# Graph transformer blocks on one core: places and order lists of the last rounds

### What does this kernel compute?

```python
nx = ln(x); q, k, v = heads(nx @ wq + bq), heads(nx @ wk + bk), heads(nx @ wv + bv)
attn = softmax(q @ k.T / sqrt(32) + where(adj > 0, 0.1 * adj * adj, -inf))
x1 = x + (attn @ v) @ wo + bo
x = x1 + gelu(ln2(x1) @ w1 + b1) @ w2 + b2
for k in range(2):
    q, kk = x @ Wq[k].T + bq[k], x @ Wk[k].T + bk[k]
    attn = softmax(where(adj == 0, -1e10, q @ kk.T / sqrt(128)))
    x = layer_norm(x + (attn @ x) @ Wc[k].T, ln_g[k], ln_b[k])
```

### Which lines change?

The round loop runs as before up to round 31; all the rounds after it are replaced by one list for each engine, `..._END`, whose entries are counted back from the end (-1 is group 31). Layer 1 of groups 29, 30 and 31 works in places that belonged to attention: xT_h and xT_l, the first 2048 columns of area (the attention scores), sN_h and sN_l, and PSUM banks 0 and 1. The last two groups have x3 in xhatN and xhat. The waits on shared places are restated for these groups. TensorE's waits for banks in the last rounds are written out for each entry; they are cut here to a few.

```diff
+TENSOR_END = [...
+              "M.up7-2", "M.down5-2", "C0.PV-3", "M.down6-2", "M.down7-2", "C1.S-4", "A.wo-1",
+              "C1.xW-4", "C0.q-2", "C0.k-2", "C1.PT-4", "M.up0-1", "C1.PV-4", "M.up1-1", "C0.S-2",
+              "M.up2-1", "M.down0-1", "C0.xW-2", "M.up3-1", "M.down1-1", "C1.q-3", "C1.k-3",
+              "M.up4-1", "C0.PT-2", "M.down2-1", "M.up5-1", "C1.S-3", "M.down3-1", "M.up6-1",
+              "C1.xW-3", "M.up7-1", "M.down4-1", "C0.PV-2", "M.down5-1", "M.down6-1", "M.down7-1",
+              "C1.PT-3", "C1.PV-3", "C0.q-1", "C0.k-1", "C0.S-1", "C0.xW-1", "C1.k-2", "C0.PT-1",
+              "C0.PV-1", "C1.q-2", "C1.S-2", "C1.xW-2", "C1.PT-2", "C1.PV-2", "C1.k-1", "C1.q-1",
+              "C1.xW-1", "C1.S-1", "C1.PT-1", "C1.PV-1"]
+SCALAR_END = [...
+VECTOR_END = [...
+GPSIMD_END = ["C1.cWb-4", "C0.rs-3", "C1.rs-4", "M.lo1-1", "C1.af-4", "M.lo3-1", "A.x1b-1",
+              "M.lo5-1", "C0.af-3", "M.lo7-1", "C1.cWb-3", "C0.rs-2", "C0.af-2", "C1.rs-3",
+              "C1.af-3", "C0.rs-1", "C1.cWb-2", "C0.af-1", "C1.rs-2", "C1.cWb-1", "C1.af-2",
+              "C1.rs-1", "C1.af-1"]
+SYNC_END = ["M.ldC-2", "C1.xT-4", "A.oT-1", "C0.xT-2", "M.mT-1", "C1.xT-3", "C1.sto-4", "M.ldC-1",
+            "C0.xT-1", "C1.xT-2", "C1.sto-3", "C1.xT-1", "C1.sto-2", "C1.sto-1"]
...
+        LATE = NG - 3
+        x3_late = (xhatN, xhat)
+        shared = dict(cT_h=cT_h, cT_l=cT_l, cq=cq[:, :], ck=ck[:, :], cW=cW, sC_h=sC_h, sC_l=sC_l, bank=6)
+        own = dict(cT_h=xT_h, cT_l=xT_l, cq=area[:, 0:512], ck=area[:, 512:1024],
+                   cW=area[:, 1024:2048].rearrange("p (b d) -> p b d", b=B), sC_h=sN_h, sC_l=sN_l, bank=0)
...
+        def late(l, g):
+
+            return l == 1 and number(g) >= LATE
+
+        def places(l, g):
+            return own if late(l, g) else shared
+
+        def x3_of(g):
+            return x3_late[number(g) - NG + 2] if number(g) >= NG - 2 else x3[:, :, :]
...
+        def need_used(eng, signals, g, l, per=1, first=()):
+
+            n = number(g)
+            if l == 0 and n >= 2:
+                eng.wait_ge(signals[1], min(n - 1, LATE) * per)
+            if l == 0 and n - 2 >= LATE:
+                eng.wait_ge(signals[0], n * per)
+            if l == 1 and n < LATE:
+                eng.wait_ge(signals[0], min(n + 2, NG) * per)
+            if l == 1 and n == LATE:
+                for signal, count in first:
+                    eng.wait_ge(signal, count)
+            if l == 1 and n > LATE:
+                eng.wait_ge(signals[1], n * per)
...
-            aheads = [int(entry[-2:]) for entry in order]
-
-            for n in range(-max(aheads), NG - min(aheads)):
-                iteration(n // 2, n % 2)
+        def run(order, order_end, iteration):
+
+            ahead = max(int(entry[-2:]) for entry in order)
+            for n in range(-ahead, NG):
+                iteration(order, n // 2, n % 2)
+            iteration(order_end, NG // 2, NG % 2)
...
                     elif stage == "C0" and what == "af":
-                        need(pool, st_out, g, 16, 0)
-                        affine(g, 0, x3[:, :, :], xh3[:, :, :])
+                        if number(g) == NG - 2:
+                            pool.wait_ge(a_xT, NG)
+                            pool.wait_ge(d_xT, NG)
+                        elif number(g) == NG - 1:
+                            pool.wait_ge(a_mT, NG)
+                            pool.wait_ge(d_mT, NG)
+                        else:
+                            need(pool, st_out, g, 16, 0)
+                        affine(g, 0, x3_of(g), xh3[:, :, :])
...
+                    elif at == ("C1.q", -3):
+                        pe.wait_ge(d_x1, NG)
...
+                    elif at == ("C1.k", -2):
+                        pe.wait_ge(d_cy[1], NG - 2)
```

More of the change, by code:

```diff
@@ L341, in turn, with iteration @@
                                        src_l.rearrange("p c b d -> p (c b d)")).then_inc(m_done, 16)
-            def iteration(it, odd):
-                for stage, what, g in steps(SYNC, it, odd):
+            def iteration(order, it, odd):
+                for stage, what, g in steps(order, it, odd):
                     if what == "xT" and stage == "N":
@@ L359, in iteration @@
                         l = int(stage[1])
-                        need_apart(sp, t_cW[1 - l], g, 1, -1 if l == 0 else 2)
-                        turn(g, cT_h, cT_l, sC_h, sC_l, a_cT[l], d_cT[l], m_cT[l])
+                        p = places(l, g)
+                        need_used(sp, t_cW, g, l, first=[(used, NG) for used in (*t_qk, *t_v)])
+                        apart(sp)
+                        turn(g, p["cT_h"], p["cT_l"], p["sC_h"], p["sC_l"], a_cT[l], d_cT[l], m_cT[l])
                     elif stage == "N":
@@ L390, in iteration @@
                         need_apart(sp, p_c[1], g, 1, 1)
-                        sp.dma_start(rows(out_dram, g), x3[:, :, :]).then_inc(st_out, 16)
+                        sp.dma_start(rows(out_dram, g), x3_of(g)).then_inc(st_out, 16)
             weights()
-            run(sp, SYNC, iteration)
+            run(SYNC, SYNC_END, iteration)
             sp.wait_ge(st_out, 16 * NG)
@@ L449, in _, with iteration @@
             NORMS = {"N": 0, "A": 1, "C0": 2, "C1": 3}
-            def iteration(it, odd):
-                for stage, what, g in steps(GPSIMD, it, odd):
+            def iteration(order, it, odd):
+                for stage, what, g in steps(order, it, odd):
                     if what == "rs":
@@ L475, in _ @@
             pool.wait_ge(prep_dve, PREP_DVE)
-            run(pool, GPSIMD, iteration)
+            run(GPSIMD, GPSIMD_END, iteration)
         @block.scalar
@@ L494, in _, with iteration @@
             act.wait_ge(const_ok, 6)
-            def iteration(it, odd):
-                for stage, what, g in steps(SCALAR, it, odd):
+            def iteration(order, it, odd):
+                for stage, what, g in steps(order, it, odd):
                     b = int(what[-1]) if what[-1].isdigit() else None
@@ L661, in _, with iteration @@
             dve.wait_ge(const_ok, 6)
-            def iteration(it, odd):
-                for stage, what, g in steps(VECTOR, it, odd):
+            def iteration(order, it, odd):
+                for stage, what, g in steps(order, it, odd):
                     b = int(what[-1]) if what[-1].isdigit() else None
@@ L809, in iteration @@
                             norm(g, 2 + l, rows3, rows3)
-            run(dve, VECTOR, iteration)
+            run(VECTOR, VECTOR_END, iteration)
         @block.tensor
@@ L882, in freed, with iteration @@
                         return
-            def iteration(it, odd):
-                for stage, what, g in steps(TENSOR, it, odd):
+            def iteration(order, it, odd):
+                for stage, what, g in steps(order, it, odd):
                     b = int(what[-1]) if what[-1].isdigit() else None
-                    step = stage + "." + what
+                    step = stage + "." + what if order is TENSOR else None
                     if step == "A.S2":
@@ L974, in iteration @@
                         freed(g, (d_cy[1], 2, 1, 1), (d_cy[0], 1, 1, 1))
+                    at = (stage + "." + what, number(g) - NG) if order is TENSOR_END else None
+                    if at == ("C0.k", -3):
+                        pe.wait_ge(d_cy[1], NG - 4)
+                    elif at == ("A.S2", -1):
+                        pe.wait_ge(d_PT, 4 * NG - 3)
+                    elif at == ("A.AV0", -1):
+                        pe.wait_ge(d_v[0], NG)
+                    elif at == ("M.up4", -2):
+                        pe.wait_ge(a_gelu, 8 * NG - 12)
+                    elif at == ("A.PT1", -1):
+                        pe.wait_ge(d_S, 4 * NG - 1)
+                    elif at == ("M.up5", -2):
+                        pe.wait_ge(a_gelu, 8 * NG - 11)
+                    elif at == ("C0.S", -3):
+                        pe.wait_ge(a_cq[0], NG - 2)
+                    elif at == ("A.S3", -1):
+                        pe.wait_ge(d_PT, 4 * NG - 2)
+                    elif at == ("M.up6", -2):
+                        pe.wait_ge(a_gelu, 8 * NG - 10)
+                    elif at == ("C0.xW", -3):
+                        pe.wait_ge(d_cS[0], NG - 2)
+                        pe.wait_ge(a_ck[0], NG - 2)
+                    elif at == ("A.PT2", -1):
+                        pe.wait_ge(d_S, 4 * NG)
+                    elif at == ("A.AV1", -1):
+                        pe.wait_ge(d_o, 4 * NG - 3)
+                    elif at == ("A.PT3", -1):
+                        pe.wait_ge(d_PT, 4 * NG - 1)
+                    elif at == ("A.AV2", -1):
+                        pe.wait_ge(d_o, 4 * NG - 2)
+                    elif at == ("C0.PT", -3):
+                        pe.wait_ge(a_cW[0], NG - 2)
+                    elif at == ("C1.k", -4):
+                        pe.wait_ge(a_cW[0], NG - 2)
+                    elif at == ("C1.q", -4):
+                        pe.wait_ge(a_cPT[0], NG - 2)
```

(119 more changed lines are left out.)

69 lines of the change are left out of this document (37 added, 32 removed), and 18 rows, old and new, of tables (SCALAR_END, VECTOR_END).

### Where does the old version spend its time?

The page is one execution under the profiler, slowest core; times in us unless marked ns, Lnnn a source line. Parts: engine busy times, 40 slices in busy tenths (PEclk is TensorE's granted clock), DMA queues, the critical chain, the costliest instruction groups (busy, mean ns, idle before and its releaser), DMA issues. The chain is left out here.

```text
span 2178.9 us, 44299 instructions
## 1 busy us (share of the span) xinstructions
PE 1916.5 (88%) x15704; PEld 1380.2 (63%) x15704; DVE 1744.0 (80%) x3397; ACT 1561.1 (72%) x2994; POOL 995.8 (46%) x1304
## 2 busy tenths in 40 slices
PE   4478899999999999999999999999999999998852
PEld 3356566666766666676666667666666666676631
DVE  3567788888888888888888888888988888887632
ACT  2367777777887777778777777788777777787531
POOL 2022334445554444555444445555454444554534
PEclk8688999999999999999999999999999999999986
DMA  3223344443334444333445444334444444333311
GB/s 116 64 62 88 84 97 105 96 102 88 83 79 94 105 98 102 98 76 85 93 93 107 93 107 95 87 83 88 100 100 107 93 107 94 84 84 66 64 34 29
DMA packets 441594, 192.46 MB, mean 88 GB/s; under 512 B 347744, under 2 KB 416352, under 8 KB 441376
## 3 DMA queue, kind: packets, MB, share of 16 engines
q1 hardware_dynamic: 440832, 188.82, 37.8%
q0 software_dynamic: 544, 0.80, 0.2%
HBM read 38.55 MB, written 16.78 MB: 25 GB/s over the span
## 5 line engine op out<-in xcount | busy, mean ns | idle before, releaser
L518 ACT ACTIVATE area<-area,nmax 128x128 f32<-128x128 f32 x1024 | 312.5, 389 | 20.3 <-DVE nmax L719 19.5
L249 PE MATMUL ps<-w_h,hid_h 128*128 128x256 f16 x1024 | 279.8, 273 | 8.4 <-POOL hid_l L256 8.4
L251 PE MATMUL ps<-w_h,hid_l 128*128 128x256 f16 x1024 | 279.3, 273 | 0.0
L250 PE MATMUL ps<-w_l,hid_h 128*128 128x256 f16 x1024 | 279.3, 273 | 0.0
L256 POOL TENSOR_TENSOR hid_l<-area,hid_h 128x512 f16<-128x512 f32 x128 | 151.1, 1181 | 262.5 <-ACT hid_h L542 262.5
L432 POOL TENSOR_TENSOR ve<-mv,eps_cols 128x4 f32<-128x4 f32 x128 | 62.9, 491 | 407.2 <-DVE mv L611 407.1
L512 ACT CAST v_h<-ps 128x512 f16<-128x512 f32 x64 | 37.2, 581 | 256.4 <-PE ps L251 256.4
L439 POOL TENSOR_TENSOR area<-area,cwb_row 128x256 f32<-128x256 f32 x128 | 91.8, 749 | 277.7 <-ACT area L572 277.7
L249 PE MATMUL ps<-rot_h,w_h 128*128 128x512 f16 x512 | 196.6, 384 | 15.9 <-DMA rot_l<-sA_l 12.6
L539 ACT ACTIVATE area<-ps,b_col 128x512 f32<-128x512 f32 x256 | 176.1, 688 | 40.6 <-PE ps L251 37.4
L251 PE MATMUL ps<-rot_h,w_l 128*128 128x512 f16 x512 | 196.2, 383 | 0.0
(11 more groups left out here) (176 smaller groups left out, 6019.0 us busy)
## 6 DMA issues: line engine op xcount, KB each, us to landing
qkS<-qk SPq DMA_DIRECT2D x384, 128.0 KB, 2.4
xin<-in_x SPq DMA_DIRECT2D x32, 512.0 KB, 3.6
adj_in<-in_adj SPq DMA_DIRECT2D x64, 256.0 KB, 2.9
out<-x SPq DMA_DIRECT2D x32, 512.0 KB, 3.8
area<-in_L_gnn_w SPq DMA_DIRECT2D x2, 1024.0 KB, 10.7
rot_h<-sA_h SPq DMA_TRANSPOSE x64, 2.8
rot_l<-sA_l SPq DMA_TRANSPOSE x64, 2.8
cT_h<-sC_h SPq DMA_TRANSPOSE x64, 2.7
```

The costliest lines, as they stand in the source:

```text
L249: pe.matmul(dst, lh, rh, start=start, stop=False, **kw)
L250: pe.matmul(dst, lh, rl, start=False, stop=False, **kw)
L251: return pe.matmul(dst, ll, rh, start=False, stop=stop, **kw)
L518: last = act.activation(sc[:, b % 2, h], sc[:, b % 2, h], ACT.Exp, bias=nmax[:, b, h:h + 1])
```

### What were the times without the change?

| | us |
|---|---|
| median of 3 runs | 2187.46 (2184.44 to 2188.03) |
| the profiled execution's own time | 2180.93 |
| its span in the trace | 2178.9 |
| TensorE busy in the span | 1916.5 (88%) |
| VectorE busy | 1744.0 (80%) |
| ScalarE busy | 1561.1 (72%) |
| GpSimd busy | 995.8 (46%) |
| TensorE busy, 1904 to 1972 us (68 us) | 62.74 |
| TensorE busy, 2108 to 2179 us (71 us) | 25.71 |

### What did the forecast say?

After group 31's MLP no engine is short; a chain through places shared by both graph layers sets the end. Terms 9.7 + 16.7 + 8 = 34 us off 2187.5 give 2153 us, range 2138 to 2168.

### What happened to the run time?

The edit saved 1.7% of the run time.

| | before | after |
|---|---|---|
| median, us | 2187.36 (4 runs, 2184.44 to 2188.03) | 2149.91 (4 runs, 2141.44 to 2153.55) |
| span of the profiled execution, us | 2178.9 | 2151.6 |
| TensorE busy, us | 1916.5 | 1912.3 |
| VectorE busy, us | 1744.0 | 1744.0 |

The ratio is 0.9834, with a 95% interval of 0.9804 to 0.9864: 30 to 43 us less, 37 by the medians. The work is the same; the time is taken out of the gaps of the last rounds.

What follows compares the result with a forecast made beforehand.

Steps and rivals of the forecast that it cites:

- The wait for the last group's transposes: Layer 1 of group 31: with xT_h and xT_l its transpose runs beside group 30, leaving the bank release; 16.7 us off.
- Layer 0's wait for GpSimd: Layer 0's residual of group 31: x3 places apart remove the wait for GpSimd's affine of group 30; 9.7 us off.
- Layer 1 of group 29 beside the MLP: Between the last x2 and layer 0's scores of group 31: the new order takes 8 of 24.8 us off.
- the slower side: Layer 1 pieces between group 31's MLP pieces hold up ScalarE and VectorE; last x2 35 us later, 2193 us; chance 0.04.
- Layer 1 of group 30: From layer 0's residual of group 31 to layer 1's of group 30: 20.05 us, said to stay.
- The tail: From the last residual to the end of the kernel: 15.5 us, said to stay.

Runs made afterwards that it cites:

- run 24: Not a run's number: the kernel before, unchanged, was run 24 times beside the first four experiments; 2183.68 us.
- the first four experiments: Against the kernel before: order alone, 0.9949; order with x3 apart, 0.9893; changed kernel with transposes put back, 0.9925; all places with the lists of before, 0.9968.

### Why the time came out near the prediction, and which steps missed

The forecast was 2153 us with 2138 to 2168 as the range; measured were 2149.91 us against 2187.36 before, ratio 0.9834 (0.9804 to 0.9864). Trace figures here are counted from the last DMAs that stack q and k, which lie ahead of all that was changed; from there the trace after is 33.3 us shorter (217.8 to 184.4).

The main cause of the gain is the order of entries in the in-order queues during the last rounds, together with rows x3 of their own for the last two groups, which part of that order needs. It is not the second set of columns and PSUM banks. A few entries moved, with every place still shared, gave 8.3 us (ratio 0.9949, 0.9929 to 0.9969). With x3 apart and three more moves it was 23.4 us (0.9893, 0.9855 to 0.9930), and with the columns and banks apart besides 23.2 us (0.9883, 0.9848 to 0.9917). All places with the lists of before gave 5.8 us (0.9968, 0.9952 to 0.9985). The changed kernel with only layer 1's transposes of the last group (31) and the pieces around them put back in the old order kept 15.0 of its 33.3 us.

**The wait for the last group's transposes: size right, cause wrong.** The prediction took 16.7 us off, since TensorE waited 18.5 us for cT_l of group 31, and said that this transpose had to wait until layer 1 of group 30 and the shared buffers were through. The step between the last two residuals did fall by 16.7 us, from 36.1 to 19.4. But with one shared set of columns and banks it fell to 18.8, once the transposes were issued ahead of the store of group 30, VectorE's norm and split stood ahead of that group's residual, and x3 was apart. With all places apart and these entries in the old order it was 38.3, and TensorE waited 18.4 us again. The wait came from the queues. In the trace before, TensorE started its last product out of the shared column at 2119.52, while VectorE's split of group 31, behind the residual of group 30, ended at 2135.06, and SyncE issued the store at 2140.62, when GpSimd's affine was done, and the transposes 0.6 us behind. That the number came out even so is luck: the change had moved these entries as well as the places. The step of the prediction that failed is the one that read a wait for `cT_l<-sC_l` as a wait for the place cT_l. The row names who ended the wait, and not what stood ahead of that DMA in its own queue.

The Trainium skill, in Perfetto Trace Analysis, section Tensor Engine Instruction (MATMUL, LD_WEIGHTS), calls the execution queues of VectorE, ScalarE and GpSimd strict FIFO. This case agrees: in the kernel with a few entries moved and every place still shared, GpSimd's bias of cW (the product of x and W of layer 1) started at 2152.56, right behind an affine that had stood waiting 3.02 us for a store, and TensorE stood 11.87 us for the bias.

**Layer 0's wait for GpSimd: mis-sized, and x3 apart was not enough for it.** The prediction took the whole 9.66 us that VectorE had waited for the affine of group 30 behind the store of x3, and took it for the x3 places. The time from the mask on the scores to the residual fell by 5.4 us, from 13.6 to 8.25. In the changed kernel the same instruction waits 4.16 us for its own matmuls, which the earlier wait had covered. Idle time before an instruction is worth only the distance to the next releaser. Nor do the places do it alone. In the trace before, GpSimd waited 3.20 us for the store:

```profile
2101.50 2.77 POOL L439 TENSOR_TENSOR x<-xh,cg_row 128x256 f32<-128x256 f32 x4 [3.20 <-DMA out<-x]
```

With all places apart and the old lists the residual still waited 8.59 us for GpSimd, whose affine stood behind the one of layer 1 of group 29. With x3 apart and that affine moved ahead, the residual waited for its matmuls.

**Layer 1 of group 29 beside the MLP: nearly right in size, by two terms that part cancel.** The estimate was 8 us of the 24.8 between the last x2 and the scores of layer 0 of the same group, which were put down to layer 1 of group 29 in the same banks. With the banks apart and the old lists the interval was still 23.1 us, so the order had to change here too. In the changed kernel it fell by 11.7 us, to 13.1. But the last x2 itself came 4.5 us later, since pieces of both graph layers now stand between the MLP's, so 7.2 are left. This later x2 is the mechanism that was named for the slower side, there with 35 us and 2193 us as the time; with 35 us added to 2153 it would have been 2188. With the same places and the moved entries, but the steady lists otherwise, and so layer 1 of group 29 behind the MLP, the kernel had 194.6 us from those DMAs to the end against 184.4. So the rest of the new lists is worth about 10 us: 14.1 in the step from x2 to layer 0's residual (35.4 to 21.3), less 4.5, and 0.6 in the two steps behind. It was tried as one piece; which entries matter most, and whether shared columns would do for it, was not tried.

**Layer 1 of group 30: said to stay, and did not.** The prediction kept 20.05 us between the residual of layer 0 of group 31 and that of layer 1 of group 30. It became 15.97. The mask on the scores comes 3.5 us after the residual begins, where it came 9.0 us after; the rest of the step is 1.3 us longer (12.4 against 11.1). The first of these is 5.4 us less, by two things. With its own banks TensorE makes q and k of group 30 without waiting for that residual: six of the twelve products are done before it, and the others start at 2100.47, ahead of the residual at 2100.73. That is 3.0 us of it. The other 2.4 came with the banks still shared, in the kernel with entries moved and x3 apart, where the mask came 6.5 us after and the step was 17.9. TensorE waited 1.81 us there and not 5.88, and its products ran at a granted clock of 1.00, where they had run at 0.53. The first product and the mask, before, in that kernel, and after (there the first of the last six products):

```profile
2109.01 0.61 PE L249 MATMUL ps<-cT_h,cqk_h 128*128 128x512 f16 x1 [5.88 <-DVE xh L801]
2116.25 0.69 DVE L780 TENSOR_TENSOR cs<-ps,biasC 128x512 f32<-128x512 f32 x1 [7.30 <-PE ps L1037]
```

```profile
2104.93 0.39 PE L275 MATMUL ps<-cT_h,cqk_h 128*128 128x512 f16 x1 [1.81 <-DVE xh L842]
2109.73 0.69 DVE L821 TENSOR_TENSOR cs<-ps,biasC 128x512 f32<-128x512 f32 x1 [4.86 <-PE ps L1078]
```

```profile
2100.47 0.38 PE L327 MATMUL ps<-xT_h,cqk_h 128*128 128x512 f16 x1
2104.27 0.66 DVE L862 TENSOR_TENSOR cs<-ps,biasC 128x512 f32<-128x512 f32 x1
```

The 4.1 us missed here and the 4.3 taken too much at layer 0 cancel, which is luck: 9.7 + 16.7 + 8 = 34 forecast, 5.4 + 16.7 + 7.2 + 4.1 = 33.4 found, which is the 33.3 of the traces within rounding.

**The tail: right.** From the last residual to the end it was 15.5 us, and it stayed so in all seven kernels.

The Trainium skill, in Perfetto Trace Analysis, section Optimization Strategy, says that a kernel whose most-contended engine changes over time may gain by interleaving those regimes. Layer 1 of group 29 beside the MLP is such a move: in the trace before, TensorE was busy for 19.22 of 20 us beside the MLP (2040 to 2060) and for 4.05 of 20 in 2120 to 2140, where the chain of waits set the time. The trace fits, with about 10 us for the lists that hold this move; the move by itself was not tried.

### What carries over to other kernels?

A list that is right for the steady rounds need not be right when entries fall away: a store at the end of one round stands ahead of the first transposes of the next, and nothing else fills the wait. When a wait names a DMA, look at what its issuing queue did just before, and follow that back, before giving the DMA's target a place of its own. Where an order can only be had with one more buffer, try both apart and together: here the moves alone gave 8.3 us, all the places alone 5.8, and the moves with x3 apart 23.4. And take from an idle interval only what lies beyond the next releaser: 9.66 us were worth 5.4.

### What did the runs show of the hardware that was not expected?

The same instructions took a different time in each execution. The last DMAs that stack q and k, in round 31, lie ahead of all changes, and they stood between 1958.47 us (the change with the transposes put back) and 1967.17 us (the change): 8.7 us of drift in the part that no kernel altered. The kernel before, run 24 times beside the first four experiments, took 2172.09 to 2190.05 us. Effects of 6 to 10 us were read from intervals behind these DMAs, where steps that no edit touched repeat within 0.2 us (the tail 15.5 to 15.6, the time to x2 107.6 to 107.8 in five kernels).

Behind the long wait TensorE also ran at the lower clock, and what the change won there was lost again further on. Before, the twelve products for q and k of group 31 followed on the 18.5 us without work. The chain of waits before shows them 0.43 us apart:

```profile
2146.34 0.43 PE ps L250
2146.76 0.43 PE ps L251
```

After, behind 1.81 us without work, the same products start 0.22 us apart in TensorE's timeline:

```profile
2118.42 0.39 PE L327 MATMUL ps<-xT_h,cqk_h 128*128 128x512 f16 x1 [1.81 <-DVE area L883]
2118.65 0.38 PE L328 MATMUL ps<-xT_l,cqk_h 128*128 128x512 f16 x1
2118.86 0.38 PE L329 MATMUL ps<-xT_h,cqk_l 128*128 128x512 f16 x1
```

The clock granted over these products was 0.50 before and 1.00 after, the levels of 1.2 and 2.4 GHz. The windows table, before, then after; the second row of each is over the last eight products of group 31, the attention weights times the product of x and W:

```profile
2145.70:2151.10 5.40, 5.28 (x12) 1.66 (x12) 0.00 (x0) 0.72 (x2) 3.55 (x6) 0.50 0.00 2
2160.60:2163.40 2.80, 2.68 (x8) 1.73 (x8) 0.00 (x0) 0.00 (x0) 0.00 (x0) 0.71 0.00 0
```

```profile
2118.40:2121.40 3.00, 2.76 (x12) 1.09 (x12) 1.78 (x8) 0.86 (x2) 0.92 (x2) 1.00 0.00 0
2132.20:2136.00 3.80, 3.75 (x8) 2.51 (x8) 0.00 (x0) 0.00 (x0) 2.04 (x3) 0.50 0.20 73
```

The Trainium skill, in TensorE: Matmul & The Clock Gate, section Wait — 56ns, not 53.3ns?, gives 426.7 and 215.7 ns from start to start for 512 columns at the two clocks, and both traces agree. For twelve products this is about 2.5 us (12 x 0.21). The length of the wait alone doesn't decide it: with all places apart and the entries moved in the steady lists, the same products stood behind a wait of only 2.67 us and were 0.43 us apart all the same.

It doesn't show in the sum: from the first of these products to the residual it takes 17.64 us now (2118.42 to 2136.06), against 17.68 before (2145.75 to 2163.43). The low clock moved to the products behind. The four transposes of the attention weights and the last eight products take 1.04 and 3.75 us after, where they took 0.66 and 2.68, which is 1.45 us. TensorE's waits between the pieces are 1.0 us longer, 6.05 against 5.05. The fall came behind a wait of 3.28 us for ScalarE, ahead of the transposes; before, that wait was 1.11 us, as the product of x and W stood between the scores and the transposes and now stands ahead of the scores.
